# Contexts turned in the maxima's buffer, other offsets for the side jobs, and a spread first batch, in an attention and mixture-of-experts kernel

## The diff under test

The context of a group leaves the score ring: it is turned in a slot of the maxima's double buffer, now `pair_ps`, with one order of maxima and contexts for both engines. It comes one unit later (offset 6 for 5), ahead of the unit's maxima. The side jobs get other offsets, so that no unit has more than one of x, q, k, v and maxT. In the first batch VectorE splits k as well as q, GpSimd zeroes `v_ext`, each part of q and k is written as soon as it is there, and ScalarE's queue writes the first batch's k.

```diff
-    T_STATS, T_X, T_Q, T_K, T_V = -LEAD - 15, -LEAD - 12, -LEAD - 10, -LEAD - 8, -4
+    T_STATS, T_X, T_Q, T_K, T_V = -LEAD - 20, -LEAD - 17, -LEAD - 13, -LEAD - 9, -LEAD - 4
...
-    T_TAKE, T_CTX = 4, 5
+    T_TAKE, T_CTX = 4, 6
...
+    pairs = []
+    for g in range(BEGIN, END):
+        pairs += [("ctx", b, grp) for b, grp in contexts(g)]
+        b, u = unit_at(g, -LEAD)
+        if b is not None:
+            pairs += [("max", b, 2 * u), ("max", b, 2 * u + 1)]
+    pair_at = {job: n for n, job in enumerate(pairs)}
...
+            def pair_of(job):
+                return pair_ps[:, pair_at[job] % 2]
+
+            def wait_pair(pe, job):
+
+                if pair_at[job] >= 2:
+                    pe.wait_ge(pair_taken, pair_at[job] - 1)
...
-                    sp.wait_ge(lo_done, b + 1)
-                    for n, j in enumerate(parts):
-                        sp.dma_start(scratch[b % 2, :, :, n].rearrange("r d p s -> (r d) (p s)"),
-                                     split[:, j]).then_inc(written, 16)
+                    for j in range(PARTS):
+                        sp.wait_ge(part_done[j], b + 1)
+                        for n in range(STACK // D):
+                            if parts[n] == j:
+                                sp.dma_start(scratch[b % 2, :, :, n].rearrange("r d p s -> (r d) (p s)"),
+                                             split[:, j]).then_inc(written, 16)
...
-                    if b is not None:
-                        put(k_split, k_scratch, K_PARTS, k_lo_done, k_written, b)
+                    if b is not None and b > 0:
+                        put(k_split, k_scratch, K_PARTS, (k_hi_done, k_mid_done, k_lo_done), k_written, b)
...
+                            pool.wait_ge(xn_done, 1)
+                            for v in v_ext:
+                                last = nc.gpsimd.memset(v[:], 0.0)
+                            last.then_inc(v_zeroed, 1)
...
+                    if g == T_K:
+                        split_first(k_full, k_rest, k_split, k_taken, k_hi_done, k_rest_done, k_mid_done, k_lo_done)
+                    for b, grp in contexts(g):
+                        normal_ctx(b, grp)
                     bm, um = unit_at(g, -LEAD)
                     if bm is not None:
                         take_max(bm, 2 * um)
-                    for grp in range(NG):
-                        b = batch_at(g, T_CTX + NT * grp)
-                        if b is not None:
-                            normal_ctx(b, grp)
-                    if bm is not None:
                         take_max(bm, 2 * um + 1)
...
+                    if g == T_PUT_K:
+
+                        for j, done in enumerate((k_hi_done, k_mid_done, k_lo_done)):
+                            act.wait_ge(done, 1)
+                            for n in range(STACK // D):
+                                if K_PARTS[n] == j:
+                                    nc.scalar.dma_start(k_scratch[0, :, :, n].rearrange("r d p s -> (r d) (p s)"),
+                                                        k_split[:, j]).then_inc(k_written, 16)
...
+                def turn_context(b, grp):
+
+                    pe.wait_ge(ctxT_done, NG * b + grp + 1)
+                    wait_pair(pe, ("ctx", b, grp))
+                    for t in range(NT):
+                        last = nc.tensor.transpose(pair_of(("ctx", b, grp))[:, 0, t * 128:(t + 1) * 128],
+                                                   ctxT[:, t * 128:(t + 1) * 128], ident[:])
+                    last.then_inc(pair_ready, 1)
...
-                    if OPS * b + n >= 2:
-                        pe.wait_ge(max_taken, OPS * b + n - 1)
+                    wait_pair(pe, ("max", b, n))
...
                     if b is not None:
                         score(b, u, 0)
                         score(b, u, 1)
+                    for bc, grp in contexts(g):
+                        turn_context(bc, grp)
                     if bm is not None:
                         score_for_max(bm, 2 * um)
```

More of the change, by code:

```diff
@@ L126, in side_jobs, with contexts @@
                 found.append(("maxT", batch_at(g, T_MAXT[half]), half))
-        for grp in range(NG):
-            if batch_at(g, T_CTX + NT * grp) is not None:
-                found.append(("ctx", batch_at(g, T_CTX + NT * grp), grp))
-        return found
+        return found
+    def contexts(g):
+        return [(batch_at(g, T_CTX + NT * grp), grp) for grp in range(NG) if batch_at(g, T_CTX + NT * grp) is not None]
     ring = []
@@ L198, in attention_moe_kernel @@
             ctx_out = sb("ctx_out", [128, 2, NT, H], FP32, one)
-            max_ps = ps("max_ps", [128, 2, 2, S], FP32, one)
+            pair_ps = ps("pair_ps", [128, 2, 2, S], FP32, one)
             ring_ps = ps("ring_ps", [128, RING, S], FP32, one)
@@ L239, in attention_moe_kernel @@
             v_done = sem("v_done", one)
-            max_scored = sem("max_scored", one)
-            max_taken = sem("max_taken", one)
+            pair_ready = sem("pair_ready", one)
+            pair_taken = sem("pair_taken", one)
             max_hi_done = sem("max_hi_done", one)
@@ L251, in attention_moe_kernel @@
             ctxT_done = sem("ctxT_done", one)
-            ctx_ready = sem("ctx_ready", one)
             inv_done = sem("inv_done", one)
-            ctx_done = sem("ctx_done", one)
             x1_done = sem("x1_done", one)
@@ L277, in wait_slot @@
                     pe.wait_ge(v_done, b + 1)
-                elif kind == "maxT":
+                else:
                     pe.wait_ge(maxT_done, 2 * b + k + 1)
-                else:
-                    pe.wait_ge(ctx_done, NG * b + k + 1)
+            def pair_of(job):
[3 more added lines that the diff above has]
+                    pe.wait_ge(pair_taken, pair_at[job] - 1)
             @block.sync
@@ L288, in load_x, with put @@
                     sp.dma_start(xin[:, b % 2], x_v[b]).then_inc(xin_in[b % 2], 16)
-                def put(split, scratch, parts, lo_done, written, b):
+                def put(split, scratch, parts, part_done, written, b):
                     if b >= 2:
@@ L340, in _ @@
                     if b is not None:
-                        put(q_split, q_scratch, Q_PARTS, q_lo_done, q_written, b)
+                        put(q_split, q_scratch, Q_PARTS, (q_hi_done, q_mid_done, q_lo_done), q_written, b)
                     b = batch_at(g, T_PUT_K)
-                    if b is not None:
-                        put(k_split, k_scratch, K_PARTS, k_lo_done, k_written, b)
+                    if b is not None and b > 0:
+                        put(k_split, k_scratch, K_PARTS, (k_hi_done, k_mid_done, k_lo_done), k_written, b)
                     for half in range(2):
@@ L402, in _ @@
                         if b is not None:
-                            pool.wait_ge(max_taken, OPS * b + OPS // 2 * (half + 1))
+                            pool.wait_ge(pair_taken, pair_at["max", b, OPS // 2 * (half + 1) - 1] + 1)
                             if b > 0:
@@ L420, in _ @@
                             pool.wait_ge(x_all_in, 16)
-                        pool.wait_ge(ctx_done, NG * (b + 1))
+                        pool.wait_ge(pair_taken, pair_at["ctx", b, NG - 1] + 1)
                         here = x_all[:, b * S:(b + 1) * S]
@@ L451, in normal_ctx @@
                 def normal_ctx(b, grp):
[L453 to L456, removed]
+                    n = pair_at["ctx", b, grp]
+                    view = pair_of(("ctx", b, grp))[:, 0].rearrange("p (t j i) -> p t j i", t=NT, j=GH)
+                    dve.wait_ge(pair_ready, n + 1)
+                    dve.wait_ge(pair_taken, n)
                     nc.vector.reciprocal(inv_sum[:], view[:, :, :, D]).then_inc(inv_done, 1)
@@ L463, in normal_ctx @@
                         view[:, :, :, 0:D], inv_sum[:].unsqueeze(3).to_broadcast([128, NT, GH, D]),
-                        ALU.mult).then_inc(ctx_done, 1)
+                        ALU.mult).then_inc(pair_taken, 1)
                 def take_max(b, n):
-                    dve.wait_ge(max_scored, OPS * b + n + 1)
+                    dve.wait_ge(pair_ready, pair_at["max", b, n] + 1)
                     half, k = divmod(n, OPS // 2)
@@ L472, in take_max, with split_first @@
                         dve.wait_ge(max_split_done, 2 * (b - 1) + half + 1)
-                    nc.vector.reduce_max(neg_max[:, half, :, pair, t], max_ps[:, n % 2], AX.X,
-                                         negate=True).then_inc(max_taken, 1)
+                    nc.vector.reduce_max(neg_max[:, half, :, pair, t], pair_of(("max", b, n)), AX.X,
+                                         negate=True).then_inc(pair_taken, 1)
+                def split_first(full, rest, parts, taken, hi_done, rest_done, mid_done, lo_done):
+                    dve.wait_ge(taken, 1)
+                    nc.vector.tensor_copy(parts[:, 0], full[:]).then_inc(hi_done, 1)
+                    dve.wait_ge(hi_done, 1)
```

(22 more changed lines are left out.)

## The computation

```
x = L0_attn_embeddings                      # (16, 512, 128) float32
x = x + attn(layernorm(x), w_qkv)           # 16 heads of 8, softmax(q k^T / sqrt(128)) v
x = x + moe(layernorm(x), gate_w, gate_up_proj, down_proj)   # 8 experts, the best 2 of each token, silu(gate) * up
```

## Baseline

| | |
|---|---|
| median of three runs | 1196.62 us (1195.88 to 1197.32) |
| the profiled execution's own time | 1196.46 us |
| its span in the profile | 1194.7 us |
| TensorE busy | 1079.9 us, 90% |
| VectorE busy | 903.8 us, 76% |
| ScalarE busy | 752.2 us, 63% |
| GpSimd busy | 406.9 us, 34% |
| granted TensorE clock, mean | 0.982 |
| maxima, 512 on VectorE | 599.9 us, 1219 ns each |
| exponentials, 1024 on ScalarE | 541.2 us, 604 ns each |

### One profiled run, no edit

The page is one execution under the profiler, slowest core; times in us unless marked ns, Lnnn a source line. Parts: engine busy times, 40 slices in busy tenths (PEclk is TensorE's granted clock), DMA queues, the critical chain, the costliest instruction groups (busy, mean ns, idle before and its releaser), DMA issues. The chain is left out here.

```text
span 1194.7 us, 19230 instructions
## 1 busy us (share of the span) xinstructions
PE 1079.9 (90%) x6000; PEld 432.4 (36%) x6000; DVE 903.8 (76%) x1437; ACT 752.2 (63%) x1408; POOL 406.9 (34%) x475
## 2 busy tenths in 40 slices
PE   1589999999999999999999999983999999999998
PEld 0122222222222222222222222222666566666565
DVE  3797988988988979889889889803776776766762
ACT  1068888887888878888878878881434334334332
POOL 3322334223224223322232240001455554554554
PEclk9989999999999999999999999996999999999999
DMA  3942242351441432523413414000223223223231
GB/s 91 255 105 68 50 109 63 64 107 39 90 106 40 91 78 43 115 55 63 108 46 83 107 29 82 2 2 28 115 90 151 80 89 150 80 89 150 80 122 57
DMA packets 63283, 100.67 MB, mean 84 GB/s; under 512 B 9056, under 2 KB 52832, under 8 KB 61152
## 3 DMA queue, kind: packets, MB, share of 16 engines
q1 hardware_dynamic: 63200, 99.65, 31.3%
HBM read 69.47 MB, written 30.15 MB: 83 GB/s over the span
## 5 line engine op out<-in xcount | busy, mean ns | idle before, releaser
L473 DVE TENSOR_REDUCE neg_max<-max_ps 128x2 f32<-128x1024 f32 x512 | 599.9, 1219 | 57.3 <-PE max_ps L621 54.6
L570 ACT ACTIVATE probs<-ring_ps 128x512 f32<-128x512 f32 x1024 | 541.2, 604 | 120.3 <-PE ring_ps L634 120.1
L634 PE MATMUL ring_ps<-q_rows,k_rows 50*128 50x512 bf16 x1024 | 306.5, 386 | 24.5 <-ACT probs L570 11.4
L621 PE MATMUL max_ps<-k_rows,q_rows 48*128 48x512 bf16 x1024 | 258.2, 393 | 34.7 <-DMA k_rows<-k_scratch 17.2
L646 PE MATMUL pv_ps<-probs,v_ext 128*32 128x512 f32 x2048 | 274.6, 608 | 0.7 <-ACT probs L570 0.7
L795 POOL TENSOR_TENSOR gate_wgt<-gate_act,route_all 128x512 f32<-128x512 f32 x128 | 165.3, 1299 | 136.0 <-ACT gate_act L949 114.1
L634 PEld LDWEIGHTS ring_ps<-q_rows,k_rows 50*128 50x128 bf16 x1024 | 76.3, 93 | 365.3 <-ACT probs L570 273.5
L892 DVE TENSOR_TENSOR hidden<-up_ps,gate_wgt 128x512 f32<-128x512 f32 x128 | 88.2, 690 | 105.8 <-POOL gate_wgt L795 100.1
L949 ACT ACTIVATE gate_act<-gate_ps 128x512 f32<-128x512 f32 x128 | 76.7, 599 | 132.7 <-PE gate_ps L965 129.3
L972 PE MATMUL y_ps<-hidden,w_down 128*128 128x512 f32 x256 | 130.5, 592 | 0.5 <-DVE hidden L892 0.5
L406 POOL CAST max_split<-neg_max 128x32 bf16<-128x32 f32 x32 | 6.7, 209 | 286.7 <-DVE neg_max L473 286.7
(11 more groups left out here) (107 smaller groups left out, 1067.0 us busy)
## 6 DMA issues: line engine op xcount, KB each, us to landing
route_all<-route_scratch SPq DMA_DIRECT2D x16, 2048.0 KB, 7.0
q_scratch<-q_split SPq DMA_DIRECT2D x96, 128.0 KB, 2.4
k_scratch<-k_split SPq DMA_DIRECT2D x96, 128.0 KB, 2.4
q_rows<-q_scratch SPq DMA_DIRECT2D x64, 192.0 KB, 5.2
k_rows<-k_scratch SPq DMA_DIRECT2D x64, 192.0 KB, 6.1
xin<-n_L_attn_embeddings_dram SPq DMA_DIRECT2D x16, 256.0 KB, 2.8
out_dram<-out_sb SPq DMA_DIRECT2D x16, 256.0 KB, 2.4
w_gu<-_L_ffn_gate_up_proj_dram SPq DMA_DIRECT2D x1, 1024.0 KB, 23.7
```

Of the source, the lines that this page charges most:

```text
L473: nc.vector.reduce_max(neg_max[:, half, :, pair, t], max_ps[:, n % 2], AX.X, negate=True).then_inc(max_taken, 1)
L570: nc.scalar.activation(probs[:, u % 2, j], slot(("score", b, GH * u + j)), ACT.Exp, scale=SCALE).then_inc(probs_done, 1)
L621: last = nc.tensor.matmul(max_ps[:, n % 2, r], q_rows[b % 2][rows, half * HALF + pair, t * 128:(t + 1) * 128], k_rows[b % 2][rows, half * ...
L634: nc.tensor.matmul(slot(("score", b, GH * u + j)), k_rows[b % 2][rows, pair, t * 128:(t + 1) * 128], q_rows[b % 2][rows, pair, :], start=T ...
```

## On the chip

Change in run time: +10.7%.

The changed kernel took 1323.38 us (median of four runs, 1320.22 to 1332.19) against 1196.58 us before: 1.107 times as long, 95% interval 1.1015 to 1.1128. The profiled execution took 1320.22 us and its span is 1318.4 us, 123.7 us more than before.

The account below looks back on a forecast made before the run. Two nearly tied loops, VectorE's maxima and TensorE's scores, bound the steady part at about 2.4 us a unit. Stalls of 14 times about 3.3 us plus 0 to 20 us from contexts, less hidden work, gave +46: 1243 us, range 1200 to 1272.

Parts of the forecast that it names:

- Two loops nearly tied at 2.4 us a unit: Steady part: VectorE's two maxima, and the loop fourth score, exponential, third score, weighing, next fourth score, each about 2.4 us.
- A stall of 2 to 4.5 us, 14 times: TensorE's first score needing the shift, due at 10 us, waits for its landing at 12; about 3.3 us each summed.
- the shift's landing: SyncE queue: the shift leaves some 8 us after the k copy and lands at 12 us.
- later if the row loads hold it up: SyncE queue: a proviso that the shift may land after 12 us because of row loads; no size given.
- less what the stall hides: In the sum: an unsized deduction from the stalls and contexts for what the stall hides.
- the contexts' 0 to 20 us: In the sum: 0 to 20 us added by contexts holding half of the maxima's buffer.
- Contexts: no gain, a loss of up to 2 us a batch: Units with a context: third score's 0.63 us ring wait goes, first maximum waits for VectorE; 3.3 to 3.7 us a unit.
- Giving the side jobs units of their own moves little: Side jobs: splitting up k and v, and maxT and context, moves little; no size given.
- The start: scores near 64 us as before: First batch: splits and writes finish 4 to 8 us sooner, but the shift stands behind weight load and batch 1's writes.
- The way to 1153 us: Strongest opposite case: shift in time, context waits (about 2.5 us a batch) gone, start keeps 6 us; faster given 0.17.
- the waits of contexts: In a context's unit the third score waits 0.63 us for VectorE to free the ring slot; about 2.5 us a batch.

## Looking back

### Why the prediction was wrong

The prediction forecast a loss by the right mechanism and sized it at 46 us; it was 127 us (1196.6 to 1323.4), outside the range of 1200 to 1272 us.

The main cause of the loss is that, on SyncE's queue, each batch's shift (the row maxima on their way into `q_rows`) left behind a later batch's k writes and row loads, so that TensorE waited 4.9 us a batch for it and then ran on for some 6 us at half its clock. With that order alone put back, one offset moved by a unit, the kernel took 1203.2 us instead of 1323.4. With that order alone made in the kernel before, it took 1365.95 us.

The balance, in the profiles' spans, which differ by 123.7 us:

| part | us | from |
|---|---|---|
| 14 stalls ahead of a batch's first score | 69 | TensorE's waits for the shift's read-back in the profile after, 4.9 us each |
| the first score late | 9 | 67.51 us, against 58.35 with the order put back |
| TensorE at the lower clock after each stall | 39 | a remainder: what is left of the 117.3 us that the order gave back, 2.8 us a batch |
| contexts in the maxima's buffer | 9 | 1201.1 us against 1192.0 with them in the ring, both with the order put back |
| the other offsets and the new start | -3 | 1192.0 us with the contexts in the ring, against 1194.7 before |

Point by point:

- *Two loops nearly tied at 2.4 us a unit, VectorE's maxima and TensorE's scores.* This fits: nothing made up for a stall. With the order put back a batch took 47.83 us; with matmuls put into the wait, the batches that kept the clock took 52.5 us, 4.7 more.
- *A stall of 2 to 4.5 us, 14 times.* The mechanism and the count were right, the size too small: 3.3 us went into the sum, and the stalls were 4.2 to 6.5 us, 4.9 in the mean, which makes 69 us instead of 46. The step that failed is the shift's landing, taken as 4 us from its write. In one batch with a wait of 6.03 us the shift left 9.2 us after the copy of k (which ended at 491.79 us), where 8 was forecast, and landed 16.5 us after it, where 12 was forecast; the first score was due at 10.5. So it took 7.3 us from leaving to landing, 5.37 of them from its write to its read-back, behind the row loads; before the change that part took 1.76 us. The prediction named this ("later if the row loads hold it up") and did not put it into the sum.
- *The sum, "less what the stall hides".* This step failed worst. A credit was taken for work hidden in the stall (about 10 us, if the contexts' 0 to 20 us are put at their middle), and none showed. What the stall brought instead was a debit that the sum had no term for: the granted clock went to 0.50 during the wait and stayed there for about 6 us of work. In the balance that is a remainder of 2.8 us a batch; the period of 55.3 us less 47.83 us with the order put back and 4.9 us of stall gives 2.5. With matmuls put into the wait, the batches that kept the clock were 2.9 us shorter than those that lost it, which gives the same size from another kernel.
- *Contexts: no gain, a loss of up to 2 us a batch.* Right. A context's unit took 3.46 us where 3.3 to 3.7 was forecast and 3.2 was measured before. Taking the contexts out of the ring frees the third score, but the maximum ahead of it in TensorE's order then waits 0.75 us for VectorE. With the shift first it cost 9 us in the whole; with the five offsets as before, the contexts left in the maxima's buffer and the new start, the period was 1.30 us above that of before.
- *Giving the side jobs units of their own moves little.* Right: with the shift first and the contexts in the ring, the period was 47.1 us against 46.8.
- *The start: scores near 64 us as before.* The forecast was 3.5 us too early: the first score came at 67.51 us after 9.20 us of waiting. It blamed the weight load and batch 1's writes. The weight load alone does not hold the shift up: with the order put back, and the weight load still ahead of it, the first shift left at 54.70 us, as soon as its data were there, and the first score came at 58.35 us. The start's own gain is real, 6.5 us, and the same queue order ate it.
- *The way to 1153 us: the shift in time, no waits of contexts, a start 6 us sooner.* It would have needed the waits of contexts to vanish. Even with the shift in time the kernel was 0.6% slower than before.

With the measured sizes put into the prediction's own sum (4.9 us a stall, 2.8 us a batch for the clock, 3 us for the first score, 9 for the contexts) it comes to 14 x 7.7 + 3 + 9 = 120 us. That is no second proof, since the 2.8 us were a remainder, but it needs no further term. Why the other offsets cost 0.35 us a batch was not tried.

### What to carry to other kernels

When offsets in a software pipeline move, list for each issuing queue the order of its transfers before and after, and look for a small transfer with a near deadline that has come to stand behind a large one, or behind a wait for something later. Price its delay by its landing behind the large transfer, not by its landing alone. A wait on TensorE can cost more than its length: here waits of 4.2 to 6.5 us brought 2.5 to 2.9 us a batch on top, from work at the lower clock behind them. Give that a term in the sum, and credit nothing as hidden unless a row shows it.

### What the runs showed of the hardware that was not expected

- In the changed kernel the shift's 16 KB write on SyncE's queue took 4.2 to 5.5 us until its read-back started, behind four loads of 192 KB on the same queue. With the order put back it mostly took 1.75 us.
- Work in the wait did not always hold the clock. The changed kernel was also run with 22 matmuls of 48 rows put ahead of each wait. In one batch TensorE ran them over 4.69 us (the trace has 21 of them) and then waited 0.19 us, and the granted clock still went from 1.00 (496 to 498 us) to 0.50 (500 to 508 us), the level of 1.2 GHz. The timeline of TensorE there:

```profile
493.75 4.69 PE L663 MATMUL ring_ps<-q_rows,k_rows 48*128 48x512 bf16 x21
498.63 0.61 PE L668 MATMUL ring_ps<-q_rows,k_rows 50*128 50x512 bf16 x2 [0.19 <-DMA q_rows<-max_scratch]
```

- In the first batch of the kernel before, VectorE's four normalising operations (from 6.49 us) took 4.37 us beside GpSimd's fills of `k_rows` (3.55 us from 6.41 us). In the changed kernel, where GpSimd's fills start behind them at 7.73 us, the same four took 1.11 us.
